# Two cross attentions in a fused decoder kernel: scores with keys as rows and four heads as columns, with softmax statistics on VectorE and GpSimd

## The diff under test

The scores are made with 128 keys as rows and four heads of 128 queries as 512 columns (a unit: one tile of keys for a group of four heads; 8 groups per attention). They lie as the value product wants them, so no probabilities are turned, and that product is 512 columns wide for four heads. What was one instruction per bank on rows becomes work across rows:

- ScalarE copies each unit's scores from PSUM to SBUF (`KEEP`), and VectorE folds them into a running elementwise maximum `top` (`MAX`). After a group's last unit TensorE turns `top`, VectorE reduces it and puts the negated maxima on four diagonals (`NEG`), and a product with ones spreads them over all rows (`ROW`).
- Per unit VectorE then adds that row (`SUB`), ScalarE takes the exponential in place (`EXP`) and the high part (`HI`), and GpSimd adds the probabilities to a running sum (`SUM`) and takes the low part (`LO`). After the group a product with ones sums over keys (`END`) and VectorE takes the reciprocal (`INV`). In each attention's last group VectorE takes the low parts and TensorE the sums (`LOV`, `PVS`).
- The next group's scores follow three units behind the present group's exponentials. Queries are made directly with features as rows, and the output projection is accumulated per group of four heads. The ring of weight buffers goes from 5 to 4; prefetches of the stages that follow move accordingly.

```diff
--- before.py
+++ after.py
...
+RING = 4
+GROUPS = 8
...
+SCORE_BANKS = 3
+OUT_BANK, MAX_BANK, WORK_BANKS, SUM_BANK = 3, 4, (5, 6, 7), 0
+DELAY = 3
...
+    def boundary(g, h, leftover):
+        o = [("INV", g)] if g >= 0 else []
+        if h + 1 < GROUPS:
+            o += [("QA", h + 1)]
+        o += leftover + [("TURN", h)]
+        if h + 1 < GROUPS:
+            o += [("QB", h + 1)]
+        o += [("NEG", h)]
+        if g >= 0:
+            o += [("OUT", g)]
+        o += [("ROW", h), ("SUB", h, 0)]
+        if h + 1 < GROUPS:
+            o += [("QCOL", h + 1)]
         return o
...
+    for g in range(GROUPS):
+        h = g + 1
+        ahead = h < GROUPS
+        new_keys = ahead and h % per_kv == 0
+        new_values = ahead and h % per_pair == 0
+        values = list(range(value_steps)) if new_values else []
+        first_values = list(range(early_values, value_steps)) if g == 0 else []
+        for i in range(tiles + DELAY):
+            k = i - DELAY
+            scored = ahead and 0 <= k < tiles
...
+            if i == 1 and new_values:
+                plan += [("WV",)]
+            if new_keys and i % 4 == 0 and i // 4 < chunks:
+                plan += [("K", i // 4)]
...
+            if values and i >= 4 and i % 2 == 0:
+                plan += [("V", values.pop(0))]
...
+            if scored:
+                plan += [("S", h, k)]
+            if 1 <= i <= tiles:
+                plan += [("HI", g, i - 1)]
+            if i < tiles:
+                plan += [("EXP", g, i)]
+            if scored:
+                plan += [("KEEP", h, k)]
+            if 1 <= i <= tiles:
+                plan += [("SUM", g, i - 1), ("LO", g, i - 1)] if ahead else [("LOV", g, i - 1)]
+            if i + 1 < tiles:
+                plan += [("SUB", g, i + 1)]
+            if scored:
+                plan += [("MAX", h, k)]
+            if 2 <= i <= tiles + 1:
+                plan += [("PV" if ahead else "PVS", g, i - 2)]
+            if i == tiles + 1 and ahead:
+                plan += [("END", g)]
+        if ahead:
+            plan += boundary(g, h, [("V", k) for k in values])
+        else:
+            plan += [("INV", g), ("OUT", g)] + [("WOA", g, 0)] + [("WO", g, j) for j in (1, 2, 3)] + [("XADD",)]
+    return plan
...
-        prob = place("prob", [TOK, 4, KMAX])
...
+        scores = place("scores", [P, SLOTS, 512])
...
+                    if kind in ("QA", "QB"):
...
+                        for h in (0, 1) if kind == "QA" else (2, 3):
+                            for c in range(DC):
+                                mm = pe.matmul(dst[:, h * P:(h + 1) * P], w[c][:, h * P:(h + 1) * P], xlnT[:, c, :],
+                                               start=(c == 0), stop=(c == 3))
+                        mm.then_inc(self.sem("q_part"), 1)
...
                     elif kind == "S":
...
-                        pe.wait_ge(*bank_read[c])
-                        h = 2 * (p % 2) + half
-                        k = slice(self.off[c], self.off[c] + self.cuts[c])
-                        three_passes(pe, banks[:, c, 0:self.cuts[c]],
-                                     [(q_hi[:, h, :], q_lo[:, h, :], k_hi[:, k], k_lo[:, k])]
+                        k = slice(tile * P, (tile + 1) * P)
+                        three_passes(pe, dst, [(k_hi[:, k], k_lo[:, k], q_hi[:], q_lo[:])]
                                      ).then_inc(self.sem("s_full"), 1)
...
+                    elif kind == "TURN":
+                        dst = bank_for(self.work_bank(t), "m_neg", t.at("m_neg") + 1)
+                        pe.wait_ge(self.sem("s_max"), t.at("s_max"))
+                        for h in range(4):
+                            mm = pe.transpose(dst[:, h * P:(h + 1) * P], top[:, h * P:(h + 1) * P], ident)
+                        mm.then_inc(self.sem("m_turned"), 1)
+                    elif kind == "ROW":
+                        pe.wait_ge(self.sem("m_diag"), t.at("m_diag"))
+                        if t.local("ROW"):
+                            pe.wait_ge(self.sem("subs"), t.at("subs"))
+                        pe.matmul(banks[:, MAX_BANK, :], ones, diag, start=True, stop=True
+                                  ).then_inc(self.sem("m_row"), 1)
+                    elif kind in ("PV", "PVS"):
...
+                        v = (v_hi[:, tile, kv * P:(kv + 1) * P], v_lo[:, tile, kv * P:(kv + 1) * P])
+                        edge = dict(start=(tile == 0), stop=(tile == self.tiles - 1))
+                        mm = three_passes(pe, banks[:, OUT_BANK, :], [(*v, pt_hi[:, buf, :], pt_lo[:, buf, :])], **edge)
+                        if kind == "PVS":
+                            if tile == 0:
+                                pe.wait_ge(*reach("ones_set", 1))
+                                pe.wait_ge(*bank_read[SUM_BANK])
+                            pe.matmul(banks[:, SUM_BANK, :], ones_r[:], pt_hi[:, buf, :], start=(tile == 0), stop=False)
+                            mm = pe.matmul(banks[:, SUM_BANK, :], ones_r[:], pt_lo[:, buf, :], start=False,
+                                           stop=(tile == self.tiles - 1))
+                        mm.then_inc(self.sem("pv"), 1)
+                    elif kind == "END":
+                        dst = bank_for(self.work_bank(t), "e_inv", t.at("e_inv") + 1)
+                        pe.wait_ge(self.sem("sums"), t.at("sums"))
+                        pe.matmul(dst, ones, total[:], start=True, stop=True).then_inc(self.sem("e_full"), 1)
...
+                    elif kind == "KEEP":
+                        u = self.unit(e)
+                        act.wait_ge(self.sem("s_full"), t.at("s_full"))
+                        if u >= SLOTS:
+                            act.wait_ge(self.sem("p_lo"), self.before.get("p_lo", 0) + u - SLOTS + 1)
+                            act.wait_ge(self.sem("sums"), self.before.get("sums", 0) + u - SLOTS + 1)
+                        nc.scalar.activation(scores[:, u % SLOTS, :], banks[:, u % SCORE_BANKS, :],
+                                             ACT.Copy).then_inc(self.sem("s_kept"), 1)
                     elif kind == "EXP":
...
-                        o, w = self.off[c], self.cuts[c]
-                        if c == 0:
-                            act.wait_ge(self.sem("neg_max"), t.at("neg_max"))
-                        nc.scalar.activation(prob[:, slot, o:o + w], banks[:, c, 0:w], ACT.Exp,
-                                             bias=stat[:, slot, 10:11], accum_out=stat[:, slot, c:c + 1]
-                                             ).then_inc(self.sem("exps"), 1)
...
+                        s = scores[:, self.unit(e) % SLOTS, :]
+                        act.wait_ge(self.sem("subs"), self.before.get("subs", 0) + self.unit(e) + 1)
+                        nc.scalar.activation(s, s, ACT.Exp).then_inc(self.sem("exps"), 1)
+                    elif kind == "HI":
+                        u = self.unit(e)
+                        act.wait_ge(self.sem("exps"), self.before.get("exps", 0) + u + 1)
+                        if u >= 3:
+                            act.wait_ge(self.sem("pv"), self.before.get("pv", 0) + u - 2)
+                        nc.scalar.activation(pt_hi[:, u % 3, :], scores[:, u % SLOTS, :],
                                              ACT.Copy).then_inc(self.sem("p_hi"), 1)
...
-                        nc.vector.tensor_reduce(stat[:, slot, 5 + c:6 + c], banks[:, c, 0:self.cuts[c]],
-                                                AX.X, ALU.max).then_inc(self.sem("max_step"), 1)
...
+                        dve.wait_ge(self.sem("s_kept"), self.before.get("s_kept", 0) + u + 1)
+                        s = banks[:, u % SCORE_BANKS, :]
...
+                            dve.wait_ge(self.sem("s_max"), t.at("s_max"))
+                            ins = nc.vector.tensor_tensor(top[:], top[:], s, ALU.max)
+                        ins.then_inc(self.sem("s_max"), 1)
...
+                    elif kind == "SUB":
+                        u = self.unit(e)
+                        s = scores[:, u % SLOTS, :]
+                        if e[2] == 0:
+                            dve.wait_ge(self.sem("m_row"), t.at("m_row"))
+                        dve.wait_ge(self.sem("s_kept"), self.before.get("s_kept", 0) + u + 1)
+                        nc.vector.tensor_tensor(s, s, banks[:, MAX_BANK, :], ALU.add).then_inc(self.sem("subs"), 1)
+                    elif kind == "LOV":
...
+                        minus(pt_lo[:, u % 3, :], scores[:, u % SLOTS, :], pt_hi[:, u % 3, :]
+                              ).then_inc(self.sem("p_lo"), 1)
...
+                    elif kind == "INV":
+                        if e[1] < GROUPS - 1:
+                            dve.wait_ge(self.sem("e_full"), t.at("e_full"))
+                        dve.wait_ge(self.sem("pv"), t.at("pv"))
+                        nc.vector.reciprocal(inv_row[:], self.end_bank if e[1] < GROUPS - 1 else banks[:, SUM_BANK, :]
```

(200 more changed lines are left out.)

315 lines of the change are left out of this document (116 added, 199 removed).

## What the kernel has to compute

```python
# layer 0 (layer 1: the same with biases, kv = context, 8 groups of 4 heads)
hidden_states = jnp.concatenate([context, latents], axis=1)
q = (latents @ Wq).reshape(b, q_len, N_KV_HEADS, N_GROUPS, HEAD_DIM)
k = (hidden_states @ Wk).reshape(b, kv_len, N_KV_HEADS, HEAD_DIM)
v = (hidden_states @ Wv).reshape(b, kv_len, N_KV_HEADS, HEAD_DIM)
scores = jnp.einsum('bqhgd,bkhd->bhgqk', q, k) * (1.0 / math.sqrt(HEAD_DIM))
attn = jax.nn.softmax(scores, axis=-1)
out = jnp.einsum('bhgqk,bkhd->bqhgd', attn, v)
return out.reshape(b, q_len, N_HEADS * HEAD_DIM) @ Wo
```

## The kernel as it stood

| | |
|---|---|
| time, median of 3 (lowest to highest) | 1344.51 us (1343.7 to 1345.73) |
| profiled execution: its time, its span | 1342.59 us, 1340.8 us |
| granted TensorE clock, mean | 0.982 of full speed |
| busy: TensorE, its weight loads | 1258.1 us (94%), 1042.7 us (78%) |
| busy: VectorE, ScalarE, GpSimd | 733.5 us (55%), 667.9 us (50%), 130.1 us (10%) |
| chain that ended last, by engine | TensorE 83%, VectorE 7%, ScalarE 5%, issue 3% |
| chain, lines 479 to 481 (three passes) and 690 (turns) | 15% + 14% + 14%, and 8% |
| ScalarE split `pt_hi`, 128x512 (line 794) | 600 ns each |
| ScalarE exponential, 128x512 (line 786) | 687 ns each |
| VectorE split `pt_lo`, 128x512 (line 807) | 687 ns each |
| VectorE maximum, 128x512 (line 868) | 683 ns each |

### Its profile

One profiled execution on the slowest core, in us unless ns is written; L12 is line 12 of the kernel. 1 busy time (PEld: TensorE's weight loads), 2 busy tenths in 40 slices (PEclk: granted clock), 3 DMA queues, 4 the chain that ended last, 5 costly groups with the idle time before them and its releaser, 6 DMA issues.

```text
span 1340.8 us, 20172 instructions
## 1 busy us (share of the span) xinstructions
PE 1258.1 (94%) x7600; PEld 1042.7 (78%) x7600; DVE 733.5 (55%) x1568; ACT 667.9 (50%) x1617; POOL 130.1 (10%) x114
## 2 busy tenths in 40 slices
PE   6999999999999897899999999999999877999996
PEld 4988888978978665588889788888978677778772
DVE  5465565446556254235644464456445467778782
ACT  4355454346546244225544453345345447778771
POOL 0000000000002000000000000000000004565560
PEclk9999999999999999999999999999999979999997
DMA  7011111031031546021010310111025266888820
GB/s 238 1 33 40 55 41 56 1 95 40 1 95 62 182 134 215 14 63 40 9 48 1 103 55 1 60 43 56 1 64 191 101 202 242 300 297 294 304 77 9
DMA packets 73772, 129.41 MB, mean 97 GB/s; under 512 B 6712, under 2 KB 19771, under 8 KB 73420
## 3 DMA queue, kind: packets, MB, share of 16 engines
q1 hardware_dynamic: 73676, 128.11, 28.9%
HBM read 127.77 MB, written 0.33 MB: 96 GB/s over the span
## 4 chain that ended last, share of the span: by engine, by line
PE 83%; DVE 7%; ACT 5%; issue 3%; DMA 1%; SPq 0%; POOL 0%; POOLq 0%; DVEq 0%; ACTq 0%
PE banks L479 15%; PE banks L480 14%; PE banks L481 14%; PE banks L690 8%; PE banks L1462 4%; PE banks L637 4%; PE banks L722 4%; PE banks L1522 3%; ACT prob L786 2%; PE banks L985 2%; PE banks L1502 2%; PE banks L1487 1%; PE banks L1488 1%; PE banks L715 1%; PE banks L1492 1%
## 5 line engine op out<-in xcount | busy, mean ns | idle before, releaser
L807 DVE TENSOR_TENSOR pt_lo<-banks,pt_hi 128x512 fp32r<-128x512 f32 (+1 forms) x272 | 182.4, 671 | 159.9 <-ACT pt_hi L794 159.8
L794 ACT ACTIVATE pt_hi<-banks 128x512 fp32r<-128x512 f32 (+1 forms) x272 | 159.6, 587 | 159.7 <-PE banks L690 158.0
L786 ACT ACTIVATE prob<-banks,stat 128x448 f32<-128x448 f32 (+1 forms) x288 | 185.4, 653 | 13.0 <-DVE stat L874 13.0
L868 DVE TENSOR_REDUCE stat<-banks 128x1 f32<-128x448 f32 (+1 forms) x288 | 175.7, 639 | 11.9 <-PE banks L481 11.8
L690 PE MATMUL banks<-const,prob 128*128 128x128 f32 x1056 | 160.8, 274 | 20.5 <-ACT prob L786 16.9
L479 PE MATMUL banks<-pt_hi,v_hi 128*128 128x256 f32 x528 | 174.1, 330 | 2.6 <-DVE heads L902 2.6
L690 PEld LDWEIGHTS banks<-const,prob 128*128 128x128 f32 x1056 | 128.2, 141 | 51.1 <-issue 26.2
L480 PE MATMUL banks<-pt_lo,v_hi 128*128 128x256 f32 x528 | 148.8, 282 | 0.0
L481 PE MATMUL banks<-pt_hi,v_lo 128*128 128x256 f32 x528 | 148.8, 282 | 0.0
L479 PE MATMUL banks<-k_hi,q_hi 128*128 128x448 f32 (+1 forms) x288 | 116.1, 403 | 2.5 <-ACT prob L786 2.5
L479 PE MATMUL banks<-wv_hi,ctx_hi 128*128 128x256 f32 x392 | 111.1, 283 | 2.2 <-DVE wv_lo L807 1.7
(11 more groups left out here) (268 smaller groups left out, 2356.1 us busy)
## 6 DMA issues: line engine op xcount, KB each, us to landing
s_w<-s_in SPq DMA_DIRECT2D x36, 1024.0 KB, 5.5
ring<-Wq SPq DMA_DIRECT2D x64, 256.0 KB, 3.4
ring<-Wo SPq DMA_DIRECT2D x64, 256.0 KB, 3.0
s_w<-s_out SPq DMA_DIRECT2D x16, 1024.0 KB, 5.5
m_wo<-m_wo SPq DMA_DIRECT2D x32, 256.0 KB, 3.0
s_acum<-acum_rows SPq DMA_DIRECT2D x16, 512.0 KB, 6.1
e_w<-e_w SPq DMA_DIRECT2D x6, 1024.0 KB, 9.6
prob<-ctxT SPq DMA_DIRECT2D x4, 896.0 KB, 10.1
```

Source lines behind the costliest of these rows:

```text
L786: nc.scalar.activation(prob[:, slot, o:o + w], banks[:, c, 0:w], ACT.Exp, bias=stat[:, slot, 10:11], accum_out=stat[:, slot, c:c + 1]).the ...
L794: nc.scalar.activation(pt_hi[:, n % 3, 0:w], bank[:, 0:w], ACT.Copy).then_inc(self.sem("p_hi"), 1)
L807: return nc.vector.tensor_tensor(out, in0, hi.bitcast(F32), ALU.subtract)
L868: nc.vector.tensor_reduce(stat[:, slot, 5 + c:6 + c], banks[:, c, 0:self.cuts[c]], AX.X, ALU.max).then_inc(self.sem("max_step"), 1)
```

## Timing with the edit

The edit cost 14.1% of the run time.

The kernel after takes 1534.22 us (median of 4, 1530.09 to 1536.92) against 1344.91 us: 1.141 times the time before (95% interval 1.138 to 1.144), 189 us more. The two attentions take it all: the first ends at 566 us of the span instead of 456, the second lasts 584 us instead of 507; the stages behind them are unchanged.

What follows compares the result with a forecast made beforehand. TensorE bounds both attentions before; after, GpSimd sets the pace in groups without new values. Layers sum to 493 us against 449 and 504 against 508, some 40 us more, put at 50: 1394 us, range 1310 to 1460.

Steps and rivals of the forecast that it cites:

- GpSimd's pace: Per unit, GpSimd's low part and full-tile addition take about 2.65 us, setting the pace in groups without new values.
- the chain between groups: Serial steps from last score to split that nothing fills: about 9 us, 14 times, about 125 us in all.
- The removed turns are worth 116 us: In TensorE-bound attentions, the 264 steps of four turns of probabilities that go are worth 116 us.
- The list: Between groups: last score, copy, maximum, turn, reciprocal, reduction, diagonal, row, subtraction, exponential, split; about 9 us.
- Groups with new values stay with TensorE: Groups where TensorE makes new values stay limited by it, 60 to 65 us; summed as 72 and three of 69.
- The first prologue: Opening stretch of layer 0's attention, put at 65 us in the sum.
- groups without new values: GpSimd sets their pace, about 45 and 42 us each; summed at 54 in layer 0, 52 in layer 1.
- the first group of the second: Layer 1's group after its 54 us prologue, put at 56 us in the sum.
- the last two: Closing groups of each attention: 54 and a last of 32 us in layer 0, 52 and 31 in layer 1.

## Looking back

### Why the prediction was right about the direction and wrong about the size

The prediction was slower, 1394 us (1310 to 1460); the time is 1534 us. The largest single cause is GpSimd's pace: it has two operations of 1.3 us (the running sum and the low part) per unit of 128 keys and four heads, 2.49 us, while TensorE needs about 1.4 us for the unit's six products. With the sum cut to one column the kernel takes 1431 us, 103 of the 189 us back, the largest effect of any one edit. The forecast had this pace right, and with it the direction. The size failed at the chain between groups, put at 9 us: GpSimd idles 14.9 us there on average. Shortening that chain gave 54 us back (one set of maxima per layer) or 55 (a copy for the reciprocal), and a later place for the splits (of new keys and values into a high and a low part) in ScalarE's and VectorE's order 52. None of these alone, nor the narrow sum with one set of maxima (1378 us), brings the kernel back to its time before; all four together do, at 1317 us. The granted clock also fell, from 0.982 to 0.948 on average; what that costs no run shows.

- **GpSimd's pace, forecast at 2.65 us per unit:** right; 2.49 was measured, somewhat less. Its price was taken from two-input operations of that size elsewhere in the kernel. The Trainium skill, GPSIMD Engine Reference, section "4.1 Engine selection", says that elementwise work on a tile belongs on VectorE, GpSimd being about twice as slow with two inputs. This trace agrees: the same low part takes 1.29 us on GpSimd and 0.69 us on VectorE, which does it in each attention's last group.
- **"The removed turns are worth 116 us":** they went, but TensorE no longer set the time in most groups: in the first attention it has work for 77% of the time from the first sum on, where it had 96% of its main stretch. With all four edits, which leave out some of the work too, the kernel is 27 us faster than before; the rest of the 116 was not seen in any run.
- **The chain between groups, forecast at 9 us:** the step that failed most. GpSimd idles 11 to 19 us there, 14.9 on average over twelve places; for 14 such places that would be some 83 us of the 147 by which the sum fell short. This estimate is an upper one, since with new values TensorE works on through much of GpSimd's gap. Two things were missing. The list had the reciprocal as one operation among eleven in 9 us; over 128x512 elements it takes 3.35 us, and it stands in front of the reduction in VectorE's order: a copy in its place saved 2.8 us per place. And at nine of the twelve places the first exponential stands behind the split of new keys, which the list did not have. One set of maxima per layer, without turn, reduction, diagonal and row, brought the idle time only from 179 to 123 us: that split held the exponential at nine places, and at two the reciprocal held up the next queries.
- **"Groups with new values stay with TensorE", 72 and 69 us:** 79 and 81 us. That TensorE and not GpSimd limits them is right: with GpSimd's sum cut to one column its work in such a group fell from 40 to 24 us, and the group still took 81.5. What failed is the size. The forecast put 60 to 65 us of products there; in the second attention TensorE was busy for 71 and stood for 10, 7.5 of them before products whose low part GpSimd had not finished. ScalarE comes to the split of new keys or values before TensorE has made them and stands there, and the exponentials behind the split wait too. At the keys of the second attention that is 149 us where it was 66 before the change; at the values of both it is 127 us, about as before (128). With the splits placed later in the order the kernel took 1482 us, 52 us less, but only 3 to 6 us less in each of these groups.
- **The first prologue, forecast at 65 us:** 96 us to the first sum, of which the first chain, from the last product of the scores on, is some 6. The waits show TensorE standing 20.8 us for the low parts of the context, in four waits, for splits which the new order puts behind the previous block's other work on ScalarE and VectorE. No run tried another order.

How the forecast of each attention compares with the trace (us, from the start to the first sum and from sum to sum):

| | first, forecast | measured | second, forecast | measured |
|---|---|---|---|---|
| prologue | 65 | 96 | 54 | 62 |
| groups without new values | 5 x 54 | 293 | 2 x 52 | 117 |
| the first group of the second | | | 56 | 68 |
| groups with new values | 72 | 79 | 3 x 69 | 244 |
| the last two | 54 + 32 | 92 | 52 + 31 | 93 |
| sum | 493 | 560 | 504 | 584 |

### What to carry to other kernels

When work is moved off the busiest engine, add up what each engine then has per step of the loop, and take the new longest one as the pace: what was saved on the old one counts only down to that. Then write out the chain across each boundary of the loop instruction by instruction, in each engine's order, with the duration of each form; an instruction that the chain does not need but that stands in front of it in the order can cost its full length every time, as the reciprocal nearly did here. And in an in-order engine, put the work on a product behind other ready work, not where the product is issued.

### What the runs showed of the hardware

A VectorE operation with all operands in SBUF can be held up until GpSimd runs out of work. The timeline of the kernel after, VectorE's split of key weights and GpSimd:
```profile
131.20 1.28 POOL L922 TENSOR_TENSOR total<-total,scores 128x512 f32<-128x512 f32 x1
...
131.72 7.49 DVE L777 TENSOR_TENSOR wk_lo<-ring,wk_hi 128x512 fp32r<-128x512 f32 x1
...
137.41 1.26 POOL L909 TENSOR_TENSOR pt_lo<-scores,pt_hi 128x512 fp32r<-128x512 f32 x1
...
140.55 1.29 POOL L922 TENSOR_TENSOR total<-total,scores 128x512 f32<-128x512 f32 x1 [1.89 <-ACT scores L763]
```
The split ends at 139.2, half a microsecond after GpSimd's last operation in a row. Over the program's twelve splits of this kind the mean is 2.52 us: three take 7.49 us, three 1.23 and six 0.68 or 0.69. Before the change, and with GpSimd's sum cut to one column, the mean is 0.68. The Trainium skill, SBUF — State Buffer, section "SBUF: two separate sides", says that VectorE with two SBUF inputs and GpSimd take one port pair as an exclusive lock for a whole instruction. The trace agrees, and the three long splits go further: VectorE did not get its turn between one GpSimd instruction and the next. In the three of 1.23 us it did, and GpSimd's next sum took 1.74 to 1.76 us instead of 1.29:
```profile
780.94 1.27 POOL L909 TENSOR_TENSOR pt_lo<-scores,pt_hi 128x512 fp32r<-128x512 f32 x1
...
781.53 1.23 DVE L777 TENSOR_TENSOR wk_lo<-ring,wk_hi 128x512 fp32r<-128x512 f32 x1
...
782.17 1.74 POOL L922 TENSOR_TENSOR total<-total,scores 128x512 f32<-128x512 f32 x1
```
Why the two cases differ, the runs do not show. After each long split GpSimd itself idled for 1.9 us, since the subtraction had waited behind the split. The operations that read a PSUM bank beside SBUF (`SUB`, `MAX`) kept their 0.68 and 0.69 us under the same load.

TensorE's clock fell in this gap between groups: the product with ones takes 1.02 us at 207.8 and, of the same shape, 1.65 us at 215.5, after TensorE had stood still for 1.9 us. The granted clock of 212 to 218 us is 0.83 on average, that of 207 to 212 us 1.00, full speed. The four output products take 3.10 us at 216.9 and 1.88 us five microseconds later. What that costs in all was not measured.
